# Two-layer attention and expert kernel: slot rows asked for two blocks ahead, bounds in 64-row tiles, and weight gathers that leave rows out

## The diff under test

- The rows of a block are asked for by SyncE two blocks ahead instead of one: at block j the rows of j+2 are loaded, and this starts with block 0.
- The matmuls that add the bound in attention 0 take 64 rows of NEGE and AUXR instead of 32, and NEGE holds its -1 in rows 0 and 64 plus the head's number instead of at every 32nd; the other rows of it are zero, so the product is the same.
- The block's expert number is no longer held to 15 in blocks that no token uses: it is 16 there, and the row index lies past the last row of the weights. The gathers get a bound, and rows past it are left out without an error, so that what lay in WGU and WD stays there.
- The gathers of down weights read their own indices, the second half of EBI. Where a block has the expert of the block before, 2048 is added to the index, which also leaves these rows out. Four small VectorE instructions are new in the routing.

```diff
--- before.py
+++ after.py
@@ -82,7 +82,7 @@
 
     matmul = transpose = activation = dma_start = memset = tensor_copy = indirect_dma_start = op
     tensor_tensor = tensor_scalar = scalar_tensor_tensor = reciprocal = reduce_max = reduce_sum = op
-    bn_stats = bn_aggr = max = max_index = op
+    bn_stats = bn_aggr = max = max_index = to_reg = op
 
 
 def host_prepare(inputs):
@@ -155,8 +155,8 @@
     g["c_eye_bf"] = np.eye(128, dtype=np.float32).astype(bf)
     nege16 = np.zeros((128, NH, 128), np.float32)
     for h in range(NH):
-        for q in range(4):
-            nege16[32 * q + h, h, :] = -1.0
+        for q in range(2):
+            nege16[64 * q + h, h, :] = -1.0
     g["c_nege16"] = nege16.reshape(128, NH * 128).astype(bf)
     qsel = np.zeros((128, NC, 128), np.float32)
     for c in range(NC):
@@ -255,7 +255,7 @@
         LNR = sb("LNR", [128, 48], F32)
         LNM = sb("LNM", [128, 128], F32)
         SLOT = sb("SLOT", [128, 2 * NTT], I32)
-        EBI = sb("EBI", [128, NB], I32)
+        EBI = sb("EBI", [128, 2 * NB], I32)
         W12 = sb("W12", [128, 2 * NTT], F32)
         SGC = sb("SGC", [128, NTT], F32)
         UCOL, ECOL = UECOL[:, 0:32], UECOL[:, 32:64]
@@ -979,7 +979,7 @@
                                  qtile(qw, pr)[r, f:TQ], start=True, stop=not is0 and kt < qw * 4, tile_position=(hi * 64, 0))
                 if is0:
                     for hi in range(2):
-                        r = slice(hi * 64, hi * 64 + 32)
+                        r = slice(hi * 64, hi * 64 + 64)
                         h = 2 * pr + hi
                         s = E.matmul(PS[b0 + hi][:, f:TQ], NEGE[r, h * 128:(h + 1) * 128],
                                      half(AUXR, qw)[r, f:TQ], start=False, stop=kt < qw * 4, tile_position=(hi * 64, 0))
@@ -1676,9 +1676,19 @@
             step()
             E.reduce_sum(RK[:, 0:NB], big, AX).then_inc(r_v.sem, r_v.tick())
             step()
-            E.tensor_scalar(RK[:, 0:NB], RK[:, 0:NB], float(NE - 1), 128.0, ALU.min, ALU.mult).then_inc(r_v.sem, r_v.tick())
+
+
+            E.tensor_scalar(RK[:, 0:NB], RK[:, 0:NB], 128.0, None, ALU.mult).then_inc(r_v.sem, r_v.tick())
+            E.memset(RK[:, 64:65], 0.0).then_inc(r_v.sem, r_v.tick())
             step()
-            E.tensor_scalar(EBI[:, :], RK[:, 0:NB], col("iota_p"), None, ALU.add).then_inc(r_v.sem, r_v.tick("blocks"))
+            E.tensor_tensor(RK[:, 65:64 + NB], RK[:, 1:NB], RK[:, 0:NB - 1], ALU.is_equal).then_inc(r_v.sem, r_v.tick())
+            E.tensor_scalar(EBI[:, 0:NB], RK[:, 0:NB], col("iota_p"), None, ALU.add).then_inc(r_v.sem, r_v.tick())
+            step()
+            E.scalar_tensor_tensor(RK[:, 64:64 + NB], RK[:, 64:64 + NB], float(NE * 128), RK[:, 0:NB], ALU.mult,
+                                   ALU.add).then_inc(r_v.sem, r_v.tick())
+            step()
+            E.tensor_scalar(EBI[:, NB:2 * NB], RK[:, 64:64 + NB], col("iota_p"), None, ALU.add).then_inc(
+                r_v.sem, r_v.tick("blocks"))
 
         def act_route(E):
             E.wait_ge(g_v.sem, g_v.at("dif"))
@@ -1836,7 +1846,7 @@
                 sh_x.sem, sh_x.tick((s, t)))
 
 
-        def pool_gather_gu(E, j):
+        def pool_gather_gu(E, j, limit):
             if j == 0:
                 E.wait_ge(cv_d.sem, cv_d.at("all"))
                 E.wait_ge(r_v.sem, r_v.at("blocks"))
@@ -1846,16 +1856,18 @@
             else:
                 E.wait_ge(h_u.sem, h_u.at("blk", j - 2, 3))
             E.indirect_dma_start(out=WGU[:, (j % 2) * 2 * WS:(j % 2 + 1) * 2 * WS], out_offset=None, in_=K.wgu[:, :],
-                                 in_offset=bass.IndirectOffsetOnAxis(ap=EBI[:, j:j + 1], axis=0)).then_inc(
+                                 in_offset=bass.IndirectOffsetOnAxis(ap=EBI[:, j:j + 1], axis=0),
+                                 bounds_check=limit, oob_is_err=False).then_inc(
                 w_gu[j % 2].sem, w_gu[j % 2].tick(j, 16))
 
-        def pool_gather_d(E, j):
+        def pool_gather_d(E, j, limit):
             if j:
                 E.wait_ge(ex_d.sem, ex_d.at(j - 1, 3))
             else:
                 E.wait_ge(g_a.sem, g_a.at("w"))
             E.indirect_dma_start(out=WD[:, :], out_offset=None, in_=K.wd[:, :],
-                                 in_offset=bass.IndirectOffsetOnAxis(ap=EBI[:, j:j + 1], axis=0)).then_inc(
+                                 in_offset=bass.IndirectOffsetOnAxis(ap=EBI[:, NB + j:NB + j + 1], axis=0),
+                                 bounds_check=limit, oob_is_err=False).then_inc(
                 w_d.sem, w_d.tick(j, 16))
 
         def sp_slot_rows(E, j):
@@ -2095,15 +2107,17 @@
             dve_tail(E)
 
         def pool_moe(E):
+
+            limit = E.to_reg(NE * 128 - 1)
             pool_scatter(E)
-            pool_gather_gu(E, 0)
-            pool_gather_d(E, 0)
-            pool_gather_gu(E, 1)
+            pool_gather_gu(E, 0, limit)
+            pool_gather_d(E, 0, limit)
+            pool_gather_gu(E, 1, limit)
             for j in range(NB):
                 if j + 2 < NB:
-                    pool_gather_gu(E, j + 2)
+                    pool_gather_gu(E, j + 2, limit)
                 if j + 1 < NB:
-                    pool_gather_d(E, j + 1)
+                    pool_gather_d(E, j + 1, limit)
             for tt in range(NTT):
                 pool_gather_y(E, tt)
 
@@ -2119,8 +2133,8 @@
                     sp_shared(E, SHARED[5])
                 elif s[0] == "blk":
                     j = s[1]
-                    if 0 < j < NB - 1:
-                        sp_slot_rows(E, j + 1)
+                    if j + 2 < NB:
+                        sp_slot_rows(E, j + 2)
                     for g in range(4):
                         sp_y_write(E, j, g)
                 else:
```

## What the kernel has to compute

```python
logits = jnp.einsum('bhid,bhjd->bhij', q, k) * D_HEAD ** (-0.5)      # layer 0, 16 heads of 64
a = jax.nn.softmax(logits + alibi + causal[None, None], axis=-1)
...
gates = jax.nn.softmax(xt @ Wg.T, axis=-1)                            # layer 1, experts
scores, inds = jax.lax.top_k(gates, TOP_K)                            # TOP_K = 2 of 16
scores = scores / jnp.sum(scores, axis=-1, keepdims=True)
g = jnp.einsum('td,ehd->teh', xt, We_gate)                            # 512 hidden per expert
u = jnp.einsum('td,ehd->teh', xt, We_up)
h = jax.nn.silu(g) * u
y_all = jnp.einsum('teh,edh->ted', h, We_down)
y_sel = jnp.take_along_axis(y_all, inds[:, :, None], axis=1)
y = jnp.sum(y_sel * scores[:, :, None], axis=1)
shared = jax.nn.silu(xt @ Ws_gate.T) * (xt @ Ws_up.T) @ Ws_down.T     # 2048 hidden
y = y + jax.nn.sigmoid(xt @ Wsg.T) * shared
```

## Where the time went without the edit

| what | value |
|---|---|
| time, median of 3 runs (lowest to highest) | 2997.43 us (2966.77 to 3116.11) |
| profiled execution: time / span of its slowest core | 2974.19 us / 2972.5 us |
| spans of the 8 cores | 2890.7 to 2972.5 us |
| PE busy over the span | 2510.2 us (84%) |
| ACT / DVE / POOL busy | 1400.2 (47%) / 1304.7 (44%) / 225.5 us (8%) |
| chain that ended last: PE / DMA / DVE / ACT | 64% / 13% / 7% / 7% |
| of the chain, DMA XSLa / XSLb from x_by_slot | 6% / 3% |
| 2150 to 2800 us (expert blocks): PE busy, granted clock, DMA | 526.66 of 650 us, 0.91, 220 GB/s |
| 300 to 700 us (attention 0): PE busy, ACT busy | 372.59 and 313.35 of 400 us |
| gathers and hardware queues, 2150 to 2900 us | 99.88 MB at 39.6% and 65.54 MB at 25.9% of the 16 engines |
| exponential of attention 0 (L1056), 128x512 | mean 622 ns, 640 of them, 352.1 us busy |
| 16 matmuls of a down product (L1932), at 2197.72 and at 2215.73 us | 3.93 and 5.69 us |

### Its profile

The page is one execution under the profiler, slowest core; times in us unless marked ns, Lnnn a source line. Parts: engine busy times, 40 slices in busy tenths (PEclk is TensorE's granted clock), DMA queues, the critical chain, the costliest instruction groups (busy, mean ns, idle before and its releaser), DMA issues.

```text
span 2972.5 us, 43966 instructions; the slowest of 8 cores (2890.7 to 2972.5 us)
## 1 busy us (share of the span) xinstructions
PE 2510.2 (84%) x15108; PEld 1177.8 (40%) x15108; DVE 1304.7 (44%) x1952; ACT 1400.2 (47%) x2076; POOL 225.5 (8%) x226
## 2 busy tenths in 40 slices
PE   4889999995699999979988988685878889687876
PEld 2433333332344444433322322232445666445554
DVE  3547543227685287255475432272212222122238
ACT  4635778992485086055346789544212112112213
POOL 0000000005000000000000000004000000000032
PEclk9988999997899999989989999897989999889988
DMA  7099988904035565554886010203466676657576
GB/s 158 29 162 162 163 144 125 115 3 89 1 60 87 103 107 82 74 120 64 135 127 100 1 30 1 81 1 127 153 222 213 214 237 217 226 178 247 201 252 241
DMA packets 122723, 375.69 MB, mean 126 GB/s; under 512 B 10864, under 2 KB 59760, under 8 KB 109584
## 3 DMA queue, kind: packets, MB, share of 16 engines
q0 software_dynamic: 63488, 236.70, 39.4%
q1 hardware_dynamic: 57696, 134.94, 15.3%
q10 hardware_dynamic: 1328, 1.26, 0.1%
HBM read 412.42 MB, written 136.84 MB: 185 GB/s over the span
## 4 chain that ended last, share of the span: by engine, by line
PE 64%; DMA 13%; DVE 7%; ACT 7%; issue 5%; another core or an unknown queue 1%; POOL 1%; SPq 1%; DVEq 0%; ACTq 0%; POOLq 0%
PE ps L1312 7%; PE ps L1291 7%; PE ps L1781 7%; DMA XSLa<-x_by_slot 6%; PE ps L1001 5%; PE ps L978 5%; PE ps L1932 4%; PE ps L934 4%; ACT PT L1061 4%; PE ps L651 3%; PE ps L1008 3%; PE ps L631 3%; DMA XSLb<-x_by_slot 3%; PE ps L984 3%; PE ps L1821 2%
## 5 line engine op out<-in xcount | busy, mean ns | idle before, releaser
L1056 ACT ACTIVATE PT<-ps,BIASC 128x512 bf16<-128x512 f32 (+3 forms) x640 | 352.1, 622 | 100.6 <-PE ps L988 55.5
L1061 ACT ACTIVATE PT<-ps,BIAP,KVC 128x1024 bf16<-128x1024 f32 (+1 forms) x320 | 321.6, 1087 | 82.6 <-PE ps L988 52.6
L1795 ACT ACTIVATE SG<-ps 128x256 bf16<-128x256 f32 (+1 forms) x188 | 85.8, 456 | 424.8 <-PE ps L1906 227.8
L978 PE MATMUL ps<-QW,ARK 64*128 64x512 bf16 (+3 forms) x1280 | 234.0, 360 | 61.1 <-ACT PT L1061 43.5
L1001 PE MATMUL ps<-PT,ARV 128*64 128x512 bf16 (+3 forms) x1280 | 244.2, 377 | 11.7 <-DVE OC L1148 7.1
L1008 PE MATMUL ps<-PT,CONES 128*64 128x512 bf16 (+3 forms) x1280 | 230.6, 356 | 4.5
L1291 PE MATMUL ps<-XB,WBF 128*128 128x512 bf16 x1024 | 225.0, 383 | 2.7 <-DVE FR L1365 2.7
L1906 PE MATMUL ps<-XTS,WGU 128*128 128x256 bf16 x1984 | 221.6, 273 | 1.2 <-DVE XTS L1893 1.2
L1312 PE MATMUL ps<-WBF,HID 128*128 128x512 bf16 x1024 | 221.3, 379 | 0.0
L1152 DVE RECIPROCAL LC<-LC 128x512 f32<-128x512 f32 x64 | 214.5, 3352 | 6.6
L1906 PEld LDWEIGHTS ps<-XTS,WGU 128*128 128x128 bf16 x1984 | 194.0, 98 | 29.3 <-issue 1.3
(11 more groups left out here) (255 smaller groups left out, 3449.9 us busy)
## 6 DMA issues: line engine op xcount, KB each, us to landing
we_gu_bf<-we_gu POOLq DMA_DIRECT2D x16, 2048.0 KB, 21.4
WBF<-w_ff POOLq DMA_DIRECT2D x32, 1024.0 KB, 9.6
we_d_bf<-we_d POOLq DMA_DIRECT2D x16, 1024.0 KB, 9.2
x_by_slot<-ZERO SPq DMA_DIRECT2D x2, 7936.0 KB, 169.4
SWa<-ws_gu_bf SPq DMA_DIRECT2D x13, 1024.0 KB, 5.2
WBKV<-w_qkv POOLq DMA_DIRECT2D x4, 2048.0 KB, 25.7
ws_gu_bf<-ws_gu POOLq DMA_DIRECT2D x1, 8192.0 KB, 86.3
XSLa<-x_by_slot SPq DMA_DIRECT2D x16, 512.0 KB
```

The costliest lines, as they stand in the source:

```text
L978: s = E.matmul(PS[b0 + hi][:, f:TQ], ARK[r, pr * T + kt * 128:pr * T + (kt + 1) * 128], qtile(qw, pr)[r, f:TQ], start=True, stop=not is0 a ...
L1056: E.activation(pt(i, hi)[:, f:TQ], PS[b0 + hi][:, f:TQ], AF.Exp, scale=0.125, bias=BIASC[:, k:k + 1]).then_inc(at_e.sem, at_e.tick((l, i)))
L1061: E.activation(both(i)[:, :, f:TQ], PSALL[:, b0 * TQ:(b0 + 2) * TQ].rearrange("p (h q) -> p h q", h=2)[:, :, f:TQ], AF.Exp, scale=KVC[:, 4 ...
```

## Expected

The prediction took TensorE to hold the chain in the expert blocks, stopped by slot rows. 2974 less 115 (blocks) less 10 (attention 0) gave about 2850; with the median a little over the profile, 2858 us, range 2815 to 2905.

## Timing with the edit

The edit saved 5.0% of the run time.

The kernel after takes 2832.53 us in the median of its runs; the ratio to the kernel before, timed beside it, is 0.9495, 95% interval [0.9377, 0.9613]. The change makes the kernel about 5% faster. The profiled execution of after took 2835.08 us with a span of 2833.3 us on its slowest core (core 3), 139.2 us less than the 2972.5 us of before; the mean span of the eight cores fell from 2929.1 to 2813.7 us, by 115.4 us. In two of the four executions of the kernel before and in one of the four of the kernel after one die ran at a lower clock; the ratio leaves these three out, the median of 2832.53 us does not.

The account below looks back on a forecast made before the run.

Parts of the forecast that it names:

- 129 us of row stops: Expert blocks: TensorE stops for slot rows, 106.9 us before XSLa and 22.0 us before XSLb transposes; nearly all go.
- low clock behind them: Expert blocks: after 15 long stops the granted clock stays lower for a while, costing about 30 us more.
- a new wait: Second block of each pair: part of the row stop becomes a wait for WD, 2 to 3 us on about ten blocks, 25 us.
- clock that stays low: Expert blocks: 10 us of the gain lost because the clock stays low with the waits for down weights.
- One figure: Expert blocks: slot rows took 7.7 to 11 us to land and would have about 20 us when asked for one block earlier.
- The step behind it: Expert blocks: leaving out repeated down weights and all weights of unused blocks removes the WD wait for about half the pairs.
- 24 of 31: Expert blocks: some 24 of 31 blocks taken as used by tokens.
- its 0.08 us: Attention 0: bound pair 0.32 us against L1001 pair 0.24 us; equal tiles save 0.08 us times 320 units, 26 us.
- the doubt about ScalarE: Attention 0: ScalarE is busy nearly as long, two 0.62 us exponentials a unit, so only 10 us of 26 us counted.
- The strongest way to the other side: Expert blocks: WD lands as late as rows, traffic stretches gathers, time near 2960 us; within 2% 0.05, slower 0.02.

## Looking back

### Why the prediction was right

The prediction was 2858 us in a range of 2815 to 2905 us, clearly faster; 2832.5 us was measured, ratio 0.9495 [0.9377, 0.9613].

**The main cause.** The kernel is faster because TensorE, which sets the end, no longer stops for the slot rows in the expert blocks. Before, it was idle 107.9 us for them in the mean of the cores (128.9 us on the slowest); after, 0.0 us. With every other part of the change in place and the rows asked for one block ahead, 71.8 us of these stops came back and the block stage took 653.1 us instead of 600.7 us. With the early rows and all weights gathered as before, none came back and the stage took 637.8 us. Since the stage took 701.4 us before, the early rows are worth 63.6 us alone and 52.4 us beside the lighter gathers; the lighter gathers are worth 48.3 us alone and 37.1 us beside the early rows. The two overlap by 11.2 us: both act on the waits for transfers in the same blocks. The lighter gathers thus carry more than the prediction gave them, which named them only as what keeps the wait for the down weights small in half of the pairs. The attention part adds its 22 us apart from them.

**The size of what goes.** The prediction took from the slowest core 129 us of row stops and some 20 to 30 us of low clock behind them, together 150 us, and took off 25 us for a new wait and 10 us for clock that stays low: 115 us net. Between the slowest cores the block stage went from 725.4 to 596.1 us, by 129.3 us. The stops were right (128.9 us), and so was the new wait (2.5 to 30.4 us). The term that was set too low is the clock: 11 us net in the prediction, 27 us in the rows, where the down products went from 141.3 to 127.2 us busy and the row transposes from 45.6 to 32.7 us, with the same number of matmuls. The slowest core is another one in each kernel (core 5 before, core 3 after), and it is chosen for being slow; on core 5 alone the stage gave 119.7 us, in the mean of the cores 100.7 us.

One figure was too kind. The prediction said that the rows take 7.7 to 11 us to land and would have about 20 us. In four of the stops of before TensorE got them only 18.4 to 18.7 us after their load was issued, and the early request gives the rows of XSLa 18.0 us (those of XSLb 31 to 38 us). That was enough in every block of every core of after, but with little to spare. One of the four:

```profile
2526.81 0.40 SPq L1869 DMA_DIRECT2D XSLa<-x_by_slot  x1
...
2545.17 1.86 PE L1878 MATMUL ps<-CEYEB,XSLa 128*128 128x128 bf16 x16 [13.07 <-DMA XSLa<-x_by_slot]
```

In these 18.4 us the gathers of weights moved 4.59 MB beside the rows, with the engines busy nearly all the time; in the 10.9 us that the rows of XSLa took from 2203.16 us it was 2.18 MB.

**The wait that changes its name.** It was said that a part of the stops turns into a wait for the down weights, about 25 us in ten blocks. Measured: 31.1 us in the mean of the cores, in 8 to 12 waits a core; the slowest core has 12, one in the second block of each pair that uses weights. The step behind it was off in one point: it was said that leaving out repeated down weights removes this wait in about half of the pairs. It only shortens it. The small packets tell which gathers were empty: in five of the twelve stretches from the gather of WD to its use over 200 packets under 512 B were seen, in the others some 100. In those five TensorE waited 1.16, 1.62, 1.32, 1.98 and 1.16 us, in the others 1.83 to 4.89 us. Here is one with an empty gather (its packets are all of 4 bytes):

```profile
2173.70 1.00 POOL L1868 DMA_INDIRECT WD<-we_d_bf,EBI  x1 [3.78 <-PE ps L1944]
...
2182.32 3.92 PE L1944 MATMUL ps<-WD,HTS 128*128 128x512 bf16 x16 [1.62 <-DMA WD<-we_d_bf,EBI]
```

No weights were moved for it, yet TensorE got on only 8.6 us after its issue. Its 2 MB neighbour in the same queue, the gate and up weights of the next block but one, was issued 4.8 us before it, and the last 16 KB packet of this neighbour ended 7.1 us after the issue of the empty gather, whose own last packet ended 0.8 us later. In all five such stretches the empty gather ended 0.8 to 2.0 us behind its neighbour. In the unused blocks, where this neighbour is empty too, the down products need WD 6.8 us after its gather was issued and do not wait; its packets had ended 5.0 us after the issue:

```profile
2620.46 1.00 POOL L1868 DMA_INDIRECT WD<-we_d_bf,EBI  x1 [3.78 <-PE ps L1944]
...
2627.30 3.92 PE L1944 MATMUL ps<-WD,HTS 128*128 128x512 bf16 x16
```

With all gathers of down weights but the first made empty the wait was still 11.3 us in the mean, about a third of 31.1 us. The Trainium skill says in "DMA: Bandwidth & Descriptors", section "Two DMAs through the same engine are not ordered", that within one queue of one DMA engine descriptors start in order; the order of the packets here agrees with it. Asking for the down weights first was not tried: WD has one buffer, which comes free 4.8 us after the half of WGU, so the gate and up weights would be asked for that much later.

**How many blocks are unused.** The prediction took 24 of 31 as used. The bytes and packets of the slowest core of after tell it: it gathered 28.3 MB less, 27 times the 1.05 MB of one gather of down weights, and had 2688 more packets under 512 B, 21 empty gathers of 128 rows. With u unused blocks (a full 2 MB and a 1 MB gather each) and r repeats, 3u + r = 27 and 2u + r = 21, so u = 6 and r = 9: 25 blocks are used. The sizes of the packets agree: behind a full gather of gate and up weights nine gathers of down weights are empty, behind an empty one six.

**Attention 0.** This term was mis-sized, and its 0.08 us was read at a step that the change leaves alone. The prediction took the 0.32 us from the bound pair to the pair behind it (L1001, 128 rows) against the 0.24 us between two pairs of the same form, made 26 us of the difference in 320 units, and counted 10 us, because ScalarE looked nearly as busy. But the bounds on 64 rows are of another form than L1001 too, and this step stays at 0.31 us. What goes is the change of form from the score pair (64 rows) to the bound pair: 0.32 us before, 0.22 us after. That the two differences are nearly of one size is luck. 0.10 us in 320 units would be 32 us; the stage gave 22.3 us, and with the bound matmuls on 32 rows again it lost 22.6 us. The rest is given back ahead of the next score pair: where full units (512 queries) follow one another, the score pairs start 1.15 us apart in the median, before 1.20 us, since the next one now comes 0.37 us behind the last pair of the unit (L1008) and not 0.32 us. The profile does not name what it waits for there; ScalarE, whose exponentials (two of 0.62 us a unit) follow one another without a gap, is the likely cause and is not shown to be it. So the doubt about ScalarE was right in kind and too large in size: over the stage ScalarE was busy 354.84 of 457.5 us before, 78%, and TensorE 437.11 us, 96%, and two thirds of the saving were kept. The Trainium skill says in "TensorEngine Tiling (Array Packing)", section "Key Properties", that a change of tiling mode drains TensorE; the 0.32 us between pairs of different form and 0.22 us between pairs of the same form agree with it.

**The sum.** Forecast for the slowest core: 115 us from the blocks and 10 us from attention, 125 us. Measured between the slowest cores: 129.3 us and 20.0 us, less 10.1 us lost outside the two stages, 139.2 us of span. The forecast of 2858 us was 25 us high: 14 us because the two terms were set 24 us too low and the 10.1 us were not foreseen, and 11 us because the median was put 8 us over the profiled execution and came out 2.6 us under it. The strongest way to the other side, that WD lands as late as the rows did, did not come: even with all weights gathered again the waits for WD were 57.4 us against 107.9 us for the rows.

### What to carry to other kernels

Where a transfer ends a wait, look at when it was asked for before you look at its size: the request one block earlier needed no further buffer and removed all of the stops, while 28.3 MB less traffic with the late request removed a third of them. Then ask what the engine reaches next, because the next single buffer takes over part of the wait (107.9 us of row stops left 31.1 us for the down weights). Where an engine is 96% busy over a stage, a saving on it can be kept in large part even if another engine looks equal within the densest unit (22.3 of 32 us here). And read a cost at the very step that the change removes: a step of the same kind beside it can stay as it was.

### What the runs showed of the hardware

- A matmul pair on tiles of 64 rows starts 0.22 us after a pair of the same form and 0.32 us after one of another form, with 512 columns each. The form of tile with fewer rows was not cheaper; with 320 units the stage was 22 us longer with the switch than without.
- A gather whose rows all lie past its bound still issues (1.00 us on GpSimd) and still leaves its packets: the gathers' queue counts 63488 packets before and after, with 236.70 and 208.40 MB. Behind a full gather of 2 MB in the same queue its last packet ended 5.9 to 8.3 us after its issue in the five stretches above, always 0.8 to 2.0 us behind the last of the full gather; behind an empty one it ended after 1.8 to 5.0 us.
- The low clock does not follow from the length of a stop alone. On the slowest core of after the 16 down products took 3.92 us behind each of the six waits for WD of 1.16 to 1.98 us (granted clock 1.00 behind the one of 1.62 us), and 5.30 (granted clock 0.68), 5.34, 6.31 and 5.22 us behind waits of 2.61, 3.27, 4.32 and 4.89 us; behind the two waits of 3.09 us they took 3.92 us. With all weights gathered again 5.55 us followed a wait of 2.32 us, and 3.92 us one of 3.16 us. Behind the stop of 13.07 us shown above the row transposes ran at the lower level (granted clock 0.50) and took 1.86 us instead of 1.06 us.
- Around the scatter of the rows, ahead of the first block, the cores of one die stand still for longer than those of the other. In after TensorE is idle 26.5, 31.2 and 31.5 us there on cores 0 to 2, behind ScalarE and VectorE, and 7.3, 11.3 and 6.1 us on cores 4, 6 and 7, for shared weights. In the profiled execution of before it was the other die (22.5 to 32.7 us on cores 4 to 7, 7.3 to 10.8 us on cores 0 to 3), and the slowest core was on it; in after it is core 3. In after core 3 starts its first block at 2120.0 us and core 7 at 2080.4 us. On core 3 ScalarE and VectorE wait there for something the profile does not name:

```profile
2054.02 0.60 ACT L1805 ACTIVATE SG<-ps 128x512 bf16<-128x512 f32 x1 [22.91 <-remote]
2054.76 3.57 PE L1791 MATMUL ps<-XB,SWb 128*128 128x512 bf16 x8 [17.16 <-issue]
...
2073.50 0.69 DVE L1818 TENSOR_TENSOR HS<-ps,SG 128x512 bf16<-128x512 f32 x1 [39.09 <-remote]
```

The stall is there with and without the change and was not followed further; what holds the engines stays open.
